# A two-step deformable product, fewer and larger transfers, and a new instruction order in a four-layer kernel on two-slot rings

## The diff under test

The deformable product of an image takes two steps of four tiles in place of four steps of two; it writes 64 partitions x 512 columns where it wrote two 64 x 128 halves. The maximum rows of layer 2 take one product, one copy and one transfer in place of eight, two and two. The stacks of layer 0 are read by 6 transfers in place of 12; those of layer 2 are written by 5 in place of 1 (twice the bytes) and read by 2 in place of 12, and the writing is issued by SyncE instead of ScalarE. Waits that an earlier wait covers are dropped or merged. All places are new and finer, and a table `EDGE` moves them for images 0 to 3 and 28 to 31.

```diff
-    "deform": (TILES // 2,), ...
+    "deform": (2,), ...
...
-        "turn": (5109, 5130, 5138, 5146, 6025, 6029, 6059, 6066),
-        "deform": (5133, 6001, 6034, 6069),
+        "turn": (5710961, 5793369, 5850033, 5944017, 6191897, 6233524, 6471778, 6511930),
+        "deform": (5947915, 6520104),
...
+EDGE = {
+    0: {
+        "PE": {"qk0": -1552316, "max0": -806468, "v0": -657833, ...
...
-            s += [(n * ROUND + place, name, n, *args) for n in range(IMAGES)]
+            s += [(n * ROUND + place + EDGE.get(n, {}).get(engine, {}).get(name, 0), name, n, *args)
+                  for n in range(IMAGES)]
...
+def latest(eng, sem, *values):
+    wait(eng, sem, max(values))
...
-                for b in range(PARTS):
-                    sp.dma_start(stat0[D * b:D * b + D, :], parts0_d[n % 2, STAT_PARTS[b], 0:D, :])...
-                    sp.dma_start(mov0[D * b:D * b + D, :], parts0_d[n % 2, MOV_PARTS[b], D:2 * D, :])...
+                for first, part, many in RUNS:
+                    rows = slice(D * first, D * (first + many))
+                    same = parts0_d[n % 2, part, 0:D, :].unsqueeze(1).broadcast_to([D, many, PX])
+                    sp.dma_start(stat0[rows, :], same).then_inc(stacks0_in, 16)
+                    sp.dma_start(mov0[rows, :], parts0_d[n % 2, 0:many, D:2 * D, :].rearrange("p d n -> d p n"))...
...
+            def spread2(n):
...
+                to, top = parts2_d[n % 2], parts2[:, 0:1, :].broadcast_to([P, 2, PX])
+                for rows, at, src in ((slice(0, P), 0, parts2[:, 0:2, :]),
+                                      (slice(0, C), 2, parts2[0:C, 1:3, :]), (slice(0, C), 4, top[0:C]),
+                                      (slice(C, P), 2, top[C:P]), (slice(C, P), 4, parts2[C:P, 1:3, :])):
+                    sp.dma_start(to[rows, at:at + 2, :], src).then_inc(parts2_out, 16)
...
-                for b in range(PARTS):
-                    for stack, part, at in ((mov2, MOV_PARTS[b], 0), (stat2, STAT_PARTS[b], C)):
-                        src = parts2_d[n % 2, part, at:at + C, :].rearrange("(h d) n -> d h n", h=HEADS)
-                        sp.dma_start(stack[D * b:D * b + D, n % 2, :, :], src).then_inc(stacks2_in, 16)
+                for stack, at in ((mov2, 0), (stat2, C)):
+                    src = parts2_d[n % 2, at:at + C, :, :].rearrange("(h d) p n -> (d p) h n", h=HEADS)
+                    sp.dma_start(stack[0:ROWS, n % 2, :, :], src).then_inc(stacks2_in, 16)
...
             def max2(n, h, t):
                 slot = take("max2", n, h, t)
-                wait(dve, neg2_done, NEGS * n)
+                if h == 0 and t == 0:
+                    wait(dve, neg2_done, NEGS * n)
...
             def deform(n, m):
                 slot = e_slot("deform", n, m)
-                for odd in range(2):
-                    px = W + (2 * m + odd) * P
-                    mm(slot[odd * C:(odd + 1) * C, 0:P], identf[:, C:P], xp[:, n % 2, px:px + P], True, False)
-                pe.wait_ge(e_read, e.count("turn", n, 2 * m + 1, use=1))
+                to, at = slot[C:P, :], W + m * HALF
+                mm(to, identf[:, C:P], xp[:, n % 2, at:at + HALF], True, False)
+                pe.wait_ge(e_read, e.count("turn", n, 4 * m + 3, use=1))
                 for q in range(5):
-                    for odd in range(2):
-                        last = mm(slot[odd * C:(odd + 1) * C, 0:P], wd[:, q, :],
-                                  ts[:, (2 * m + odd) % 4, q * P:(q + 1) * P], False, q == 4)
+                    last = mm(to, wd[:, q, :], ts[:, :, q * P:(q + 1) * P], False, q == 4)
...
-            def mrow2(n, b):
-                slot = e_slot("mrow2", n, b)
+            def mrow2(n):
+                slot = e_slot("mrow2", n)
                 pe.wait_ge(neg2_done, NEGS * n + NEGS)
-                for t in range(4):
-                    last = mm(slot[0:2 * HEADS, t * P:(t + 1) * P],
-                              neg2[:, 4 * b + t, :, :].rearrange("p r h -> p (r h)"), identb[:])
+                mm(slot[0:C, 0:P], neg2[:].rearrange("p r h t -> p (r h t)"), identb[:])...
...
             def exp2(n, w, h):
                 slot = take("exp2", n, w, h)
-                wait(act, pv2_done, 16 * n + w - 1)
+                if w < 2 and h == 0:
+                    wait(act, pv2_done, 16 * n + w - 1)
...
             def deform(n, m):
...
-                for odd in range(2):
-                    px = (2 * m + odd) * P
-                    last = act.activation(x1[:, n % 4, px:px + P], slot[odd * C:(odd + 1) * C, 0:P], ACT.Relu,
-                                          bias=bn[odd * C:(odd + 1) * C, 3:4])
+                act.activation(x1[:, n % 4, m * HALF:(m + 1) * HALF], slot[C:P, :], ACT.Relu, bias=bn[C:P, 3:4])...
```

More of the change, by code:

```diff
@@ L72 @@
 }
-ROUND = 1000
+ROUND = 1000000
 PLACE = {
     "SP": {
[L78 to L85, removed]
+        "load": (3447280,),
+        "spread0": (3603065,),
+        "stacks0": (3619862,),
+        "in0": (4415701,),
+        "map": (4578740,),
+        "spread2": (5801872,),
+        "stacks2": (5824490,),
+        "rows2": (6968469,),
+        "store": (9243626,),
@@ L99 @@
[L99 to L105, removed]
@@ L106 @@
-        "sigma": (9127,),
+        "split0": (4313006, 4319451, 4356213),
+        "max0": (4639558, 4754376, 4754626, 4756752, 4756863, 4795770, 4867502, 4883337),
+        "neg0": (4945263, 4956970),
+        "out0_norm": (5262929, 5265118, 5265195, 5268451),
+        "offset": (5297224, 5298751, 5298759, 5305603, 5305962, 5311390, 5320712, 5330594, 5366109, 5368881, 5386156,
+            5396439),
+        "scale": (5428778, 5531682, 5563833, 5573567, 5586204, 5603664, 5607892, 5642446, 5651954, 5720836, 5727659,
+            5769378, 5775991, 5855290, 5866389, 5892672, 5905376, 5915174, 5933758, 5950405, 6016830, 6022016,
+            6025299, 6122705, 6203589, 6210542, 6224284, 6233127, 6244168, 6250438, 6278543, 6281747, 6286483,
+            6293179, 6293180, 6315204, 6334901, 6350982, 6385572, 6396633),
@@ new lines @@
+        "v0": (4836269,),
+        "mrow0": (4914310, 4914764),
+        "exp0": (4936967, 4989683, 4998306, 5001005, 5019919, 5065765, 5081072, 5096243, 5099542, 5109003, 5109245,
+            5122426, 5128118, 5130164, 5132570, 5134011),
+        "pv0_end": (5160165,),
+        "out0": (5202591,),
+        "back0": (5250940,),
+        "conv": (5283439,),
+        "offsets": (5308199,),
+        "turn": (5710961, 5793369, 5850033, 5944017, 6191897, 6233524, 6471778, 6511930),
+        "deform": (5947915, 6520104),
@@ L137 @@
+        "stat": (6599137,),
[13 rows of a table added]
+        "sums": (8921315,),
+        "back2": (9062858,),
+        "proj": (9405286,),
+        "x2t": (9802532,),
+        "sigma": (9865576,),
     },
     "ACT": {
[L139 to L146, removed]
@@ L147 @@
-        "deform": (5105, 6010, 6029, 6055),
-        "normalise": (6081,),
[8 rows of a table removed]
[L157 to L160, removed]
+        "high0": (4339003,),
+        "v0": (4924072,),
+        "mrow0": (5032225, 5033599),
+        "exp0": (5040627, 5078758, 5084783, 5085290, 5089356, 5114286, 5122326, 5125250, 5126728, 5132085, 5132086,
+            5136662, 5139112, 5142576, 5143313, 5147609),
+        "attended0": (5165918,),
+        "back0": (5243110,),
@@ new lines @@
+        "conv_copy": (5296041, 5299916),
+        "turn": (5742085, 5846575, 5948246, 6054796, 6194854, 6211259, 6434435, 6499476),
+        "deform": (6059908, 6511223),
+        "normalise": (6645931,),
[9 rows of a table added]
+        "attended": (8964545,),
+        "back2": (9104830,),
+        "proj": (9388991,),
+        "x2t": (9883426,),
+    },
+}
+EDGE = {
+    0: {
+        "PE": {"qk0": -1552316, "max0": -806468, "v0": -657833, "mrow0": -264777, "exp0": -204843, "pv0_end": -26701,
+                "out0": -56725, "back0": -16017, "conv": -32017, "offsets": 5844, "turn": 8034, "deform": 25881,
[4 rows of a table added]
+                "sums_norm": 13330, "sigma": 42430},
+        "ACT": {"high0": -354377, "v0": -458632, "mrow0": -118065, "exp0": -56426, "attended0": -58882,
+                "back0": 71403, "conv_copy": 214432, "turn": -9099, "deform": 11565, "normalise": 16838,
+                "high2": 40464, "v2": -71072, "mrow2": -11093, "exp2": -395, "attended": -4724, "back2": 5654,
+                "proj": 2751, "x2t": 30740},
+        "POOL": {"gather": -982734},
+        "SP": {"load": -686112, "spread0": -638199, "stacks0": 128439, "in0": 7116, "map": 171743, "spread2": 17410,
+                "stacks2": 236698, "rows2": -139836, "store": 182483},
+    },
+    1: {
+        "PE": {"qk0": 54044, "max0": 15536, "v0": -218871, "mrow0": -51333, "exp0": 15149, "pv0_end": 33091,
+                "out0": 15239, "back0": 21653, "conv": -2672, "offsets": 14723, "turn": -4412, "deform": 13408,
[4 rows of a table added]
+                "sigma": -19190},
```

(157 more changed lines are left out.)

90 lines of the change are left out of this document (34 added, 56 removed), and 66 rows, old and new, of tables (EDGE, PLACE).

## What the kernel has to compute

```python
# layer 0: self-attention over the 1024 pixels, 16 channels for q and k
attn = softmax(einsum('bci,bcj->bij', q, k), axis=1)
x = x + gamma * einsum('bci,bij->bcj', v, attn)
# layer 1: 3x3 deformable convolution; offsets come from 3x3 convolutions of x
sampled = gather(y0, x0)*(1-wy)*(1-wx) + gather(y0, x0+1)*(1-wy)*wx \
        + gather(y0+1, x0)*wy*(1-wx) + gather(y0+1, x0+1)*wy*wx      # 9 taps
out = einsum('nkhwc,ock->nohw', sampled, w_deform)
x = relu(batch_norm(out) + x)
# layer 2: group norm (8 groups), 4-head self-attention, projection
x = x + proj(softmax(q.T @ k / sqrt(16)) @ v)
# layer 3: whitening over all images (needs the covariance of every image)
x = (wm @ (x - mean)) * weight + bias
```

## Baseline

| what | value |
|---|---|
| median of 3 runs | 4018.54 us (4015.15 to 4027.15) |
| profiled execution | 4026.93 us, span 4025.1 us |
| TensorE matmul busy | 3421.4 us (85%), 19368 records |
| VectorE busy | 3240.3 us (81%) |
| GpSimd busy | 2538.3 us (63%) |
| ScalarE busy | 2191.0 us (54%) |
| chain that ended last | PE 36%, DVE 18%, POOL 16%, issue 13%, DMA 9%, ACT 8% |

### Its profile

One profiled execution on the slowest core, in us unless ns is written; L12 is line 12 of the kernel. 1 busy time (PEld: TensorE's weight loads), 2 busy tenths in 40 slices (PEclk: granted clock), 3 DMA queues, 4 the chain that ended last, 5 costly groups with the idle time before them and its releaser, 6 DMA issues.

```text
span 4025.1 us, 57775 instructions
## 1 busy us (share of the span) xinstructions
PE 3421.4 (85%) x19368; PEld 1476.4 (37%) x19368; DVE 3240.3 (81%) x4331; ACT 2191.0 (54%) x4065; POOL 2538.3 (63%) x2308
## 2 busy tenths in 40 slices
PE   4556988998988989988989999889898898897885
PEld 1233333443333334444333344333333444433222
DVE  4468898888888988888889888888898888887623
ACT  1222655555666655655566555555666555565470
POOL 0777766676766676667666666677676676676000
PEclk9767999999999999999999999999999999998897
DMA  1355434554555444545454345555544455554204
GB/s 27 106 122 126 118 109 114 124 126 119 129 126 126 105 121 117 125 118 133 121 125 111 114 116 125 121 130 122 124 112 119 115 126 121 124 125 119 39 6 170
DMA packets 263397, 460.32 MB, mean 114 GB/s; under 512 B 124596, under 2 KB 131776, under 8 KB 263104
## 3 DMA queue, kind: packets, MB, share of 16 engines
q0 software_dynamic: 110592, 302.14, 27.4%
q1 hardware_dynamic: 137408, 120.95, 15.9%
q10 hardware_dynamic: 15104, 33.56, 2.4%
HBM read 390.74 MB, written 65.15 MB: 113 GB/s over the span
## 4 chain that ended last, share of the span: by engine, by line
PE 36%; DVE 18%; POOL 16%; issue 13%; DMA 9%; ACT 8%; SPq 0%; DVEq 0%; ACTq 0%
POOL G L463 16%; PE o L805 13%; PE dring L805 10%; PE ering L805 10%; DMA G<-table_d,idx 8%; DVE mx L672 6%; DVE gs L603 4%; ACT p L1148 2%; ACT xp L1098 2%; PE ering L868 1%; DVE bnst L621 1%; DVE gs L606 1%; ACT xr L1098 1%; PE ering L898 1%; PE dring L861 1%
## 5 line engine op out<-in xcount | busy, mean ns | idle before, releaser
L463 POOL DMA_INDIRECT G<-table_d,idx x2304 | 2538.1, 1102 | 1196.0 <-issue 676.6
L1148 ACT ACTIVATE p<-ering 128x512 f32<-128x512 f32 x2048 | 1130.7, 594 | 455.1 <-PE ering L805 441.8
L672 DVE TENSOR_REDUCE mx<-dring 128x1 f32<-128x1024 f32 x1024 | 1231.0, 1217 | 128.5 <-PE dring L805 118.0
L805 PE MATMUL dring<-stat,mov 96*128 96x512 bf16 x2560 | 797.7, 405 | 236.6 <-DVE mx L672 164.3
L603 DVE TENSOR_TENSOR gs<-G,wt 128x768 f32<-128x768 f32 x768 | 709.6, 948 | 334.4 <-DMA G<-table_d,idx 311.2
L805 PE MATMUL ering<-mov,stat 98*128 98x512 bf16 x2560 | 909.6, 392 | 76.7 <-ACT p L1148 27.4
L805 PEld LDWEIGHTS ering<-mov,stat 98*128 98x128 bf16 x2560 | 221.9, 98 | 947.3 <-ACT p L1148 661.7
L805 PE MATMUL o<-p,va 128*32 128x512 f32 x4096 | 553.9, 611 | 0.0
L805 PE MATMUL o<-p,v 128*128 128x512 f32 x1024 | 550.3, 619 | 0.3 <-ACT p L1064 0.3
L1064 ACT ACTIVATE p<-ering 128x512 f32<-128x512 f32 x512 | 305.6, 597 | 361.8 <-PE ering L805 359.6
L805 PEld LDWEIGHTS dring<-stat,mov 96*128 96x128 bf16 x2560 | 243.6, 103 | 609.2 <-DVE mx L672 238.7
(11 more groups left out here) (166 smaller groups left out, 2626.3 us busy)
## 6 DMA issues: line engine op xcount, KB each, us to landing
G<-table_d,idx POOLq DMA_INDIRECT x2304
parts_d<-parts ACTq DMA_DIRECT2D x32, 768.0 KB, 3.9
mov<-parts_d SPq DMA_DIRECT2D x192, 128.0 KB
stat<-parts_d SPq DMA_DIRECT2D x192, 128.0 KB
table_d<-xt SPq DMA_DIRECT2D x256, 64.0 KB
xin<-in_x SPq DMA_DIRECT2D x32, 256.0 KB
xint<-in_xt SPq DMA_DIRECT2D x32, 256.0 KB
x_d<-x SPq DMA_DIRECT2D x64, 128.0 KB, 6.7
```

Source lines behind the costliest of these rows:

```text
L463: pool.indirect_dma_start(G[:, t % 2, CORNERS * C * k:CORNERS * C * (k + 1)], None, table_d[n % 2], bass.IndirectOffsetOnAxis(idx[:, n % 2 ...
L672: dve.tensor_reduce(mx2[:, h, t:t + 1], slot[:], AX.X, ALU.max).then_inc(d_read, 1)
L805: return pe.matmul(to, lhsT, rhs, start=start, stop=stop)
L1148: act.activation(p2[:, w % 2, h, :], slot[:], ACT.Exp).then_inc(e_read, 1)
```

## Timing with the edit

The kernel now needs 3.0% more time.

The kernel after takes 4140.95 us (median of 8 runs, 4137.93 to 4147.81), the kernel before on the same chip 4019.51 us: ratio 1.0304, 95% interval 1.029 to 1.0318. It is 121 us slower, where a faster kernel was forecast, and above the range given.

What follows compares the result with a forecast made beforehand. No engine is full (TensorE 90%, VectorE 87%, ScalarE 60%); fixed orders and two-slot rings set the period. Terms +40, -70, -10 and -30 us sum to about -70 us, giving 3950 us, range 3850 to 4085 us.

Steps and rivals of the forecast that it cites:

- a third of it, +40 us: Deformable product on one TensorE half: 3.8 us more an image, 120 us in all, a third counted: +40 us.
- The gain from fewer evictions, -70 us: ScalarE's eight evictions an image become two; half of TensorE's 90.3 and 50.6 us waits for them goes: -70 us.
- -10 us for waits and transfers: One maximum-row step in place of two, shorter transfer queues and dropped waits, mostly off the path: -10 us.
- -30 us for the new places: New places in the steady rounds and at the edges: -30 us in the likeliest case.
- The strongest counter-case: Two 5 us blocks on in-order TensorE starve both rings, all 120 us land, about 4090 us; slower had chance 0.26.
- the gain from the order: What the new places in the steady rounds and at the edges were to give: -30 us in the likeliest case.
- The 116 us an image: Steady-stretch time of an image, from 5223 matmul records per thousand us and 605 for each image.

## Review

### Why the prediction was wrong

**Main cause.** The deformable product was put on one column half of TensorE and joined into two steps of four tiles. It needs 369.6 us of TensorE where it needed 225.2 us, and each step is a block of 5.4 us in which TensorE, which works in order, fills no other slot. ScalarE stood idle for 5.29 us in front of the eviction of one, VectorE for 4.05 us in front of the statistics that read it, and the chain of work that ended last runs through the whole block. With both halves working again, and all else as in the kernel after but for four evictions an image instead of two, the kernel took 3982.07 us in place of 4140.95 us: 159 us, more than the whole loss of 121 us (measured apart: beside them the kernel before took 4023.35 and 4019.51 us).

**Either half of the form, undone alone, takes the loss away.** With the product still on one half, but in four steps that stand apart, the kernel took 4018.44 us, 123 us below the kernel after; the same four steps back to back in pairs took 4113.03 us. In the old order, too, the joined form is the dear one: four one-half steps took 3955.22 us, and two joined ones, in two of the four places, 4092.97 us, against 4023.35 us of before. The shares don't add up to the 159 us, as halves that run at once also make a block half as long; what the 36 us between 4018.44 and 3982.07 us belong to was not tested.

TensorE's time in the profiled executions, in us, from the pages (busy and span), the groups by shape (product with shortcut), and their differences (idle):

| kernel | span | busy | of it the product | idle |
|---|---|---|---|---|
| before | 4025.1 | 3421.4 | 225.2 | 603.7 |
| after | 4134.3 | 3572.5 | 369.6 | 561.8 |
| after, both halves | 3979.6 | 3391.0 | 209.3 | 588.6 |
| after, four one-half steps in pairs | 4112.6 | 3558.9 | 392.0 | 553.7 |
| after, four one-half steps apart | 4016.1 | 3520.8 | 398.1 | 495.3 |
| before, four one-half steps | 3958.7 | 3509.3 | 386.8 | 449.4 |

From before to after TensorE's busy time grew by 151 us and its idle time fell by only 42 us.

**The step that failed: "a third of it, +40 us".** The forecast added 120 us of product and put a third of it on the path, because TensorE was idle for 10% of the time. The size was fair: 3.8 us an image were taken and 4.5 us measured, and five products back to back took 4.46 us, 0.89 us each, where 0.9 us was estimated. The share on the path was wrong: the new form cost 159 us in place of 40 us, as the run with both halves shows. Idle time can only be filled where it lies. Three ways of adding much the same work gave -68 us (four steps apart, in the old order), +70 us (two steps, in the old order) and, in the new order, 159 us between one half and both. A share of idle time does not tell which one it will be.

**The gain from fewer evictions, -70 us, was half of a sum that counts one wait twice.** The forecast added two rows of TensorE's waits for the evictions, 90.3 and 50.6 us, and took half. The 90.3 us are waits of its weight loads and the 50.6 us waits of its products; 64.7 of the 90.3 us lie in front of the 3x3 convolutions, just where the 50.6 us lie. These convolutions need both slots, and there the copies of the image end the wait in the kernel after: 48.2 us for the products, and for the weight loads

```profile
L958 PEld LDWEIGHTS ering<-xp,woff 128*32 128x32 f32 x384 | 26.9, 126 | 84.4 <-ACT xr L1234 62.7 <-issue 21.7
```

In one image of before the copies ended 0.75 us ahead of the evictions (2024.39 and 2025.14 us), so faster evictions had at most that to give there: 24 us in 32 images, an estimate. A wait that two things end almost together is not shortened by speeding up one of them.

**The other gains, -10 us for waits and transfers and -30 us for the new places, were not measured one by one.** The kernel after with both halves working has all of them, and four evictions an image in place of eight; it runs 41 us faster than before, where the forecast had -110 us for the three terms. The stretch before the last stage still kept VectorE busy for only 19.59 of 100 us.

**The strongest counter-case named the mechanism** (two 5 us blocks starve both rings), and slower was given 0.26. But its time, about 4090 us, is not what its words add up to: if all 120 us land and nothing is given back, 4018.54 us become about 4139 us, 2 us from the measured 4140.95 us. That would have been luck in the number, since the new form cost 159 us and the rest of the change gave back 41 us. And the range ended at 4085 us, below this case's own 4090 us. The lesson is in the weights: that term had a row behind each number, the gain from the order had none.

**The period.** The 116 us an image, reckoned from the count of records, is 2 us more than the 113.9 us from one copy to the next; nothing hangs on it.

**The clock.** An idle stretch of TensorE can be followed by one at the lower clock. In before, from 2106 us on:

```profile
2106.00:2108.00 2.00, 0.71 (x14) 0.46 (x10) 2.00 (x3) 0.72 (x2) 1.70 (x2) 1.00 0.96 264
2108.00:2110.00 2.00, 0.28 (x2) 0.17 (x3) 2.00 (x3) 0.00 (x0) 1.43 (x2) 1.00 0.33 98
2110.00:2112.00 2.00, 2.00 (x9) 1.26 (x8) 1.92 (x2) 0.68 (x2) 1.66 (x2) 0.52 0.36 96
2112.00:2114.00 2.00, 2.00 (x5) 0.85 (x4) 1.22 (x1) 1.10 (x2) 1.39 (x3) 0.62 0.29 100
```

TensorE is busy 0.71 and 0.28 of 2 us, and in the next 4 us the granted clock is 0.52 and 0.62 of the full one. By the trace's clock records between 500 and 3600 us the lower level, 1.2 GHz in place of 2.4, was granted for 148 us in before, 181 us in after, 133 us in after with both halves, 31 us in after with four one-half steps apart, and 3 us in before with four one-half steps. Half of that time is lost where TensorE is the limit, an estimate: (148 - 3)/2 = 72 us between before and the last of these kernels. By the table, all products but the deformable one took 3196.2 us in before and 3122.5 us in that kernel, 74 us less. The Trainium skill, "TensorE: Matmul & The Clock Gate", under Terms, reckons the penalty in the same way, as the throttled time times the missing share of the clock; the trace agrees in size. Between after and after with both halves the same sum gives (181 - 133)/2 = 24 us of the 159.

**The halves.** A step with ten products of 256 columns, two at a time on the two halves, does the same work as one with five of 512 columns on one half; with the shortcut they took 209.3 and 369.6 us in all, a factor of 1.77. The Trainium skill, "TensorEngine Tiling (Array Packing)", under Theoretical Speedup, gives up to 2x for a dimension of at most 64; the trace agrees.

**How the 123 us from two joined steps to four apart split.** Between the two profiled executions, 118 us apart, TensorE's idle time fell by 66 us and its busy time by 52 us, though the product itself took 28 us more: all other products took 80 us less. Over the whole executions the lower level was granted for 465 and 301 us; half of the difference, 82 us, is the clock's share by the same estimate.

**What stays open.** Moving the steps apart also leaves one step of 2.8 us instead of a block of 5.4 us between an image's last tiles and its statistics, whose wait fell from 108.5 us in pairs to 33.0 us. Whether the shorter block or this shorter way from tile to statistics pays was not tested; a kernel that keeps the long block and lets VectorE do other work first would tell. Two steps on both halves in the old places were not tried, nor steps apart on both halves in the new ones.

### What to carry to other kernels

On an in-order engine that feeds two-slot rings, how a product is cut and placed can matter more than its total: cut a long product so that no block is longer than the other engines have work for, and put the pieces where the engine would otherwise wait. Before widening a product, look at whether its small pieces run at once on different column halves; here the wider product on one half had half the instructions and took 1.77 times as long. Count a saved wait only when the next thing that would end it is known, and count it once where an engine's weight loads and products wait for the same thing.

### What the runs showed of the hardware that was not expected

With the deformable product alone changed, to four steps on one half, it took 161.6 us more of TensorE and the kernel before became 68 us faster. In TensorE's time of the profiled executions the product adds 161.6 us, the other products take 74 us less, and idle time shrinks by 154 us: the longer product filled stretches in which TensorE had waited, and the clock stayed up. Before, and with this product:

```profile
500.00:3600.00 3100.00, 2791.71 (x16298) 1218.20 (x16297) 2688.18 (x3544) 1850.01 (x3436) 2152.09 (x1952) 0.98 0.49 121
```

```profile
500.00:3600.00 3100.00, 2929.28 (x15314) 1250.83 (x15312) 2747.18 (x3632) 1862.90 (x3406) 2197.49 (x1996) 1.00 0.50 123
```

The mean granted clock went from 0.98 to 1.00, the lower level from 148 to 3 us. More work on the busiest engine was worth more than less, as long as it filled gaps. The same edit halved ScalarE's evictions, from eight to four an image, and no run sets that part aside.
